# A decoder layer on 8 cores: attention norms moved to ScalarE, loads reissued, engine orders rewritten

**Profiler page.** One profiled execution on the slowest core, in us unless ns is written; L12 is line 12 of the kernel. 1 busy time (PEld: TensorE's weight loads), 2 busy tenths in 40 slices (PEclk: granted clock), 3 DMA queues, 4 the chain that ended last, 5 costly groups with the idle time before them and its releaser, 6 DMA issues. The chain is left out here.

```text
span 164.1 us, 3182 instructions; the slowest of 8 cores (160.4 to 164.1 us)
## 1 busy us (share of the span) xinstructions
PE 127.2 (78%) x1118; PEld 98.0 (60%) x1118; DVE 115.5 (70%) x274; ACT 81.1 (49%) x174; POOL 67.9 (41%) x99
## 2 busy tenths in 40 slices
PE   6569729987999999999999994779585863774360
PEld 6557516543796959788979873547283752662240
DVE  1459997667864939259628669589784677999960
ACT  3364410252593041799472414339698895392211
POOL 8210960491060032017660059001967568920722
PEclk9999975999999999999999997899999598589567
DMA  4699999985000000000000000000000000000001
GB/s 141 134 287 213 142 131 267 315 192 168 5 0 0 0 6 0 0 4 0 0 2 4 2 4 0 0 4 0 0 4 2 0 0 2 4 0 32 0 32 64
DMA packets 11327, 8.87 MB, mean 54 GB/s; under 512 B 1328, under 2 KB 11056, under 8 KB 11312
## 3 DMA queue, kind: packets, MB, share of 16 engines
q1 hardware_dynamic: 10624, 8.28, 20.6%
q10 hardware_dynamic: 688, 0.39, 0.8%
HBM read 8.14 MB, written 0.52 MB: 53 GB/s over the span
## 5 line engine op out<-in xcount | busy, mean ns | idle before, releaser
L446 POOL TENSOR_TENSOR ve<-mv,eps_ln 128x1 f32<-128x1 f32 x12 | 3.8, 318 | 42.9 <-DVE mv L1070 24.4
L1394 PE MATMUL bank<-xt_h,w_h 128*128 128x256 f16 x40 | 12.2, 304 | 7.5 <-issue 3.2
L1503 PEld LDWEIGHTS bank<-v_sb,probT 128*128 128x128 f32 x128 | 15.0, 192 | 2.5 <-issue 1.7
L1503 PE MATMUL bank<-v_sb,probT 128*128 128x65 f32 x128 | 15.6, 275 | 0.0
L671 ACT ACTIVATE probT<-bank 128x512 f32<-128x512 f32 x16 | 8.9, 601 | 12.5 <-PE bank L1491 12.5
L1521 PE MATMUL bank<-wo_w,oT 128*128 128x256 f32 x64 | 14.8, 381 | 0.1
L963 DVE TRANSPOSE_TENSOR_REDUCE tmax<-bank 128x16 f32<-128x512 f32 x16 | 10.5, 692 | 6.1 <-PE bank L1474 6.1
L383 POOL TENSOR_TENSOR qT<-qT,prob2T 128x512 f32<-128x512 f32 x6 | 8.0, 1349 | 14.8 <-DVE prob2T L953 14.8
L728 ACT ACTIVATE stage<-bank,conv_sb 128x128 f32<-128x128 f32 x32 | 12.2, 479 | 2.4 <-PE bank L1394 1.8
L704 ACT ACTIVATE prob2T<-bank 128x512 f32<-128x512 f32 x16 | 8.8, 600 | 8.0 <-PE bank L1592 8.0
L1521 PEld LDWEIGHTS bank<-wo_w,oT 128*128 128x128 f32 x64 | 11.7, 190 | 1.7 <-issue 0.2
(11 more groups left out here) (160 smaller groups left out, 329.6 us busy)
## 6 DMA issues: line engine op xcount, KB each, us to landing
stage<-in_w_t SPq DMA_DIRECT2D x2, 1024.0 KB, 10.4
stage<-in_w_qkv SPq DMA_DIRECT2D x8, 128.0 KB, 6.4
wo_w<-in_w_o SPq DMA_DIRECT2D x1, 1024.0 KB, 17.0
stage<-in_w_qkv SPq DMA_DIRECT2D x2, 256.0 KB, 4.8
ct_in<-in_ctx_t SPq DMA_DIRECT2D x2, 256.0 KB, 6.5
x_in<-in_x SPq DMA_DIRECT2D x1, 512.0 KB, 14.5
out<-x_in SPq DMA_DIRECT2D x4, 128.0 KB, 1.9
xt_in<-in_x_t ACTq DMA_DIRECT2D x2, 128.0 KB, 4.6
```

What stands on the lines that cost most here:

```text
L1394: last = mm(out_, lhsT, rhs, start=(k == 0), stop=(k == n - 1))
L1503: last = mm(bank[A_W[b][u]][:, (h - lo) * (DH + 1):(h - lo + 1) * (DH + 1)], probT[:, b % 2, g, i, :], v_sb[:, b, g, :], start=True, stop= ...
```

**Old kernel.**

- time, median of 3 (lowest, highest): 163.99 us (162.76, 177.77)
- profiled execution: its own time, span of its slowest core: 165.91 us, 164.1 us
- spans of the cores: 160.4 to 164.1 us
- busy: PE, DVE, ACT, POOL: 127.2, 115.5, 81.1, 67.9 us (78, 70, 49, 41%)
- granted TensorE clock, 20 to 40 us: 0.83
- ScalarE copy, 128 x 256 f32: 0.38 us

**Computes.**

```python
x = layernorm(x + self_attention(x))            # 16 query heads, 4 key/value heads of 64, rotary, Wo, bo
x = layernorm(x + cross_attention(x, ctx, mask))  # 16 heads of 16, biases, mask * -1e9
x = layernorm(x + ffn(x))
# layernorm(x) = (x - mean) / sqrt(var + 1e-5), no scale, no shift; x is 32 x 128 x 256
# ffn: h = bit_linear(x, w1); h = silu(depthwise_conv3(h) + b); bit_linear(h, w2), hidden size 1024
# bit_linear: x rounded to 127 steps of its row's largest value, w to -1, 0, 1 by its mean |w|
```

**Modification.** The mean and rstd of an attention norm stay on GpSimd, which now makes a 128 x 1 bias, -mean * rstd; ScalarE then applies scale and bias in one pass. The first loads change queue and order: the first two sequences' x go first on SP, tables early, and the first four query loads go out from ScalarE's queue. On all engines the calls stand in a new order, with new bank tables and waits. The core of the diff:

```diff
 # SP and ACT queues
+            load_x(sp, 0)
             load_kv(0, H * DH)
-            for i in range(HG):
-                load_q(i)
+            sp.dma_start(tab[:, :, :], tables).then_inc(l_tab, 16)
+            for i in range(2, HG):
+                load_q(sp, i)
             load_x(sp, 1)
...
             def load_first():
-                load_x(act, 0)
-                act.dma_start(tab[:, :, :], tables).then_inc(l_tab, 16)
+                for i in range(2):
+                    load_q(act, i)
 # the norms
-            def a_layernorm(b):
-                pool.wait_ge(a_rstd, b + 1)
-                pool.tensor_scalar(x1[:, b, :], res1[:, b % 2, :], mv1[:, b, 0:1], rstd1[:, b, 0:1],
-                                   ALU.subtract, ALU.mult).then_inc(a_x1, 1)
+            def norm_bias(rstd_done, mv, factor, out_, done, value):
+                pool.wait_ge(rstd_done, value)
+                pool.tensor_scalar(out_, mv[:, 0:1], factor, -1.0, ALU.mult, ALU.mult).then_inc(done, 1)
...
+            def normed(out_, in_, nb_done, factor, bias, done, value):
+                act.wait_ge(nb_done, value)
+                act.activation(out_, in_, ACT.Identity, scale=factor, bias=bias).then_inc(done, 1)
+
+            def a_layernorm(b):
+                normed(x1[:, b, :], res1[:, b % 2, :], a_nb, rstd1[:, b:b + 1], nb1[:, b:b + 1], a_x1, b + 1)
+
+            def b_layernorm(b):
+                normed(x2[:, b, :], res2[:, b % 2, :], b_nb, rstd2[:, b:b + 1], nb2[:, b:b + 1], b_x2, b + 1)
 # VectorE's order, its beginning
             pick_partitions()
-            weights_low(0)
             a_tokens_low(0, 0)
             a_tokens_low(0, 1)
+            weights_low(0)
...
+            weights_low(4)
             a_rope(0)
-            weights_low(4)
+            a_tokens_low(1, 0)
+            a_vsum(0, 0)
+            a_tokens_low(1, 1)
+            a_vsum(0, 1)
             a_rope(1)
             weights_low(5)
             a_rope(2)
-            a_tokens_low(1, 0)
-            a_vsum(0, 0)
-            a_tokens_low(1, 1)
             cross_weights_low()
-            a_vsum(0, 1)
...
-            a_negative(1)
-            a_own_blocks(1)
-            a_rope(5)
             a_inverse(0, 0)
 # (a_rope(5) now stands ahead of a_col_max(0, 0))
 # TensorE's order, its beginning
             a_project_q(1, 1)
-            a_project_v(0)
-            turn_mask()
-            a_project_k(1, (t_copied, 1))
-            a_project_q(2, 0, (a_prod, 2))
+            a_project_k(1)
+            a_project_q(2, 0)
+            a_project_v(0, (t_copied, 1))
+            a_project_v(1, (a_prod, 2))
             a_project_q(2, 1, (a_prod, 4))
-            b_project_k(0, (a_prod, 4))
-            a_scores(0, (a_prod, 6), (a_v, 1), (m_copied, 1))
-            b_project_k(1, (a_prod, 8))
-            a_project_v(1, (b_k, 2))
-            a_turn_max(0, (a_prod, 10))
-            a_scores(1, (a_prod, 10), (b_k, 4), (a_v, 2), (a_nmax, 1))
+            a_project_q(3, 0, (a_prod, 4))
+            turn_mask((a_prod, 6))
+            a_project_q(3, 1, (a_prod, 6))
+            b_project_k(0, (a_v, 1))
+            a_scores(0, (a_v, 2), (a_prod, 10), (m_copied, 1))
+            b_project_k(1, (a_prod, 10))
+            b_project_v(0, (b_k, 2))
+            a_turn_max(0, (a_prod, 12))
+            a_scores(1, (a_prod, 12), (b_k, 4), (b_v, 1), (a_nmax, 1))
             a_shift(0)
-            a_project_q(3, 0, (a_exp, 1))
-            a_turn_max(1, (a_exp, 2))
-            a_project_q(3, 1, (a_exp, 3))
...
 # ScalarE's order: the ternary weights of the feed-forward
-            a_exps(3, 1)
-            ternary_round(0)
-            a_exps(3, 2)
-            ternary_round(1)
-            ternary_shift(0)
-            a_exps(3, 3)
-            ternary_shift(1)
...
             b_exps(1, 3)
+            ternary_round(0)
+            a_layernorm(3)
+            c_inputs(0)
+            b_raws(1)
             a_x1s(3)
-            b_raws(1)
+            ternary_round(1)
             b_queries(3)
-            c_inputs(0)
+            b_outT(1)
+            ternary_shift(0)
             b_exps(2, 0)
+            ternary_shift(1)
```

More of the change, by code:

```diff
@@ L45 @@
 LEFT_VECTOR, LEFT_POOL = ((3, 0), (3, 1)), ((0, 0), (0, 1), (1, 0), (1, 1), (2, 0), (2, 1))
[L46 to L51, removed]
+SCALE_VECTOR, SCALE_POOL = ((0, 1), (1, 0), (1, 1), (2, 0), (2, 1), (3, 0), (3, 1)), ((0, 0),)
+K_PROJ = (0, 6)
+Q_PROJ = ((2, 3), (4, 5), (7, 2), (3, 5))
+A_V = (1, 0)
 TABLES_T = 1
[L53 to L74, removed]
+MASK_T = 4
+A_S = ((0, 6, 4, 2), (5, 7, 1, 3), (0, 4, 2, 5), (2, 4, 1, 5))
+A_MAXT = (3, 4, 6, 3)
+A_W = ((0, 6, 0), (7, 1, 7), (2, 0, 5), (4, 2, 4))
+A_OT = ((2, 4, 2), (0, 4, 0), (5, 2, 5), (5, 5, 5))
+A_WO = (6, 4, 0, 1)
+A_X1T = (6, 3, 2, 0)
+B_K = (1, 7)
+B_V = (1, 0)
+B_Q = (3, 6, 1, 1)
+B_S = ((1, 6, 3, 7), (6, 3, 7, 0), (2, 4, 5, 6), (3, 7, 1, 0))
+B_MAXT = (2, 2, 7, 5)
+B_W = (6, 1, 6, 3)
+B_RT = (7, 3, 2, 4)
+B_OT = (7, 0, 5, 6)
+B_WO = (4, 4, 6, 3)
+C_X = (7, 5, 5, 5)
+C_UP = ((2, 4), (1, 0), (4, 7), (6, 2))
+C_TH = ((2, 7), (2, 3), (0, 4), (7, 5))
+C_SPREAD = (2, 1, 1, 0)
+C_DOWN = (6, 3, 4, 3)
+W_TOTAL = 3
 def count(per_batch, b, j):
@@ L291, in decoder_layer, with rows, load_q @@
         block = ctx.enter_context(nc.Block())
+        def rows(w, c):
+            return w.rearrange("(c p) n -> p c n", p=P)
+        def load_q(engine, i):
+            for a in range(2):
+                at = (a * HG + i) * P
+                engine.dma_start(piece(None, 1 + i)[:, :, a * P:(a + 1) * P], rows(w_qkv, KC)[:, :, at:at + P]).then_inc(l_w[1 + i], 16)
         def load_x(engine, z):
@@ L314, in load_kv @@
                 sp.dma_start(piece(None, n), rows(w_qkv, KC)[:, :, lo:lo + 256]).then_inc(l_w[n], 16)
[L316 to L319, removed]
             def load_tokens(dst, src, done):
@@ L526, in c_norm_bias @@
             def c_norm_bias(c):
[L527 to L531, removed]
+                b = FFN[c][0]
+                norm_bias(c_rstd, mv3[:, b, :], rstd3[:, b:b + 1], nb3[:, b:b + 1], c_nb, c + 1)
             def c_scale_h(c, i):
@@ L767, in c_layernorm @@
             def c_layernorm(c):
[L768 to L771, removed]
+                b = FFN[c][0]
+                normed(res3[:, b, :], res3[:, b, :], c_nb, rstd3[:, b:b + 1], nb3[:, b:b + 1], c_out, c + 1)
             load_first()
-            weights_high(0)
             a_tokens_high(0, 0)
             a_tokens_high(0, 1)
+            weights_high(0)
             weights_high(1)
@@ L796, in _ @@
             a_exps(0, 3)
-            ternary_sum(0)
+            ternary_sum(1)
+            a_outT(0, 0)
+            a_outT(0, 1)
+            a_outT(0, 2)
             a_exps(1, 0)
-            ternary_sum(1)
             a_exps(1, 1)
-            a_outT(0, 0)
             a_exps(1, 2)
-            a_outT(0, 1)
             a_exps(1, 3)
-            a_outT(0, 2)
+            a_layernorm(0)
+            a_x1s(0)
+            b_queries(0)
             a_exps(2, 0)
@@ L815, in _ @@
             a_outT(2, 1)
-            a_exps(3, 0)
+            b_exps(0, 0)
             a_outT(2, 2)
-            b_queries(0)
-            a_exps(3, 1)
-            ternary_round(0)
-            a_exps(3, 2)
-            ternary_round(1)
-            ternary_shift(0)
-            a_exps(3, 3)
-            ternary_shift(1)
-            a_x1s(1)
-            b_exps(0, 0)
             b_exps(0, 1)
-            b_queries(1)
+            a_layernorm(1)
             b_exps(0, 2)
-            a_x1s(2)
             b_exps(0, 3)
             b_raws(0)
+            a_x1s(1)
+            b_queries(1)
+            b_outT(0)
+            a_layernorm(2)
+            a_exps(3, 0)
+            a_exps(3, 1)
+            a_exps(3, 2)
+            a_x1s(2)
+            a_exps(3, 3)
+            b_queries(2)
             a_outT(3, 0)
-            b_queries(2)
-            b_outT(0)
             a_outT(3, 1)
+            b_layernorm(0)
             a_outT(3, 2)
@@ L1221, in _ @@
             a_moments(0)
+            a_col_max(2, 0)
+            a_col_max(2, 1)
+            a_inverse(1, 0)
+            a_col_max(2, 2)
+            a_divide(1, 0)
+            a_col_max(2, 3)
+            a_inverse(1, 1)
+            a_divide(1, 1)
+            a_negative(2)
+            a_own_blocks(2)
+            a_inverse(1, 2)
+            a_divide(1, 2)
+            b_mask_scores(0, 0)
+            b_col_max(0, 0)
+            b_mask_scores(0, 1)
+            b_mask_scores(0, 2)
+            a_inverse(2, 0)
@@ L1222, in _ @@
+            b_col_max(0, 1)
+            b_mask_scores(0, 3)
+            a_inverse(2, 1)
+            b_col_max(0, 2)
+            a_inverse(2, 2)
+            b_col_max(0, 3)
+            a_divide(2, 0)
+            a_divide(2, 1)
+            a_divide(2, 2)
+            b_negative(0)
+            b_own_blocks(0)
+            a_residual(1)
+            a_stats(1)
+            a_moments(1)
             a_col_max(3, 0)
```

(117 more changed lines are left out.)

358 lines of the change are left out of this document (121 added, 237 removed).

**Predicted.** Limits: an early TensorE stop behind VectorE, TensorE from 44 to 100 us, then waits alternating between all engines. Gains of 4.2, 1.2 and 0.5 us sum to 5.9 from 164.0, less about 1: 159 us, range 154 to 165.

**Outcome.**

| | before | after |
|---|---|---|
| time, median (lowest, highest) of 4 each, on one chip | 164.32 us (162.76, 177.77) | 172.41 us (171.5, 174.37) |
| profiled execution: own time, span of its slowest core | 165.91, 164.1 us (core 6) | 172.17, 170.3 us (core 2) |
| spans of the cores | 160.4 to 164.1 us | 163.7 to 170.3 us |
| busy: PE, DVE, ACT, POOL | 127.2, 115.5, 81.1, 67.9 us | 131.1, 117.5, 85.2, 57.9 us |

A forecast was written before the change was run, and what follows sets the result against it.

The forecast's parts named there:

- I take off about 1 us: Deduction from the 5.9 us sum: ternary weights' rounding moves from TensorE's busy stretch to the feed-forward's start, meeting some gain.
- The rival named for the other side: Four ternary passes between cross-attention exponentials delay these by 8 us, giving 167 us; chance only for slower by over 2%: 0.15.
- The stop of TensorE at 20.4 us goes: Early in the kernel, TensorE's 3.15 us stop and most of the slow clock behind it should go.
- The first scores' maxima start no earlier: On VectorE, one more rotary call, about 2.7 us, precedes the first scores' maxima, so they start no earlier.
- 4.2 us less where TensorE is the limit: TensorE's later stretch: a query projection (2.9 us) and a cross-attention value projection (about 1.3 us) move into the former gap.
- Earlier x loads, 0.5 us: At the loads of x: loading x earlier may give 0.5 us.
- The norms, 1.2 us: Final chain: GpSimd's 1.22 us pass becomes 0.27 us bias plus 0.4 us ScalarE pass; 0.4 saved, about three times.

**Why the prediction was wrong.**

159 us within 154 to 165 was forecast, and faster; measured were 172.41 us against 164.32, ratio 1.0507 (1.0393 to 1.0621).

**The main cause: two new orders behind the second cross-attention that hold each other.** The shift is the product on TensorE that subtracts the softmax maximum. On the median core everything from the shift of the second cross-attention to the end takes 71.9 us after and 66.1 before; up to that shift the median core is not late (94.7 against 95.1 us). In that stretch the change put the four ternary passes of about 2 us each on ScalarE, and their clamps on GpSimd, among the last cross-attentions, and on TensorE the third cross-attention's shift ahead of the fourth one's scores. With the ternary work alone put back into the middle of the kernel the stretch took 71.3 us (ratio 1.0418), with the scores alone put back ahead of the shift 71.8 us (ratio 1.0406), with both 67.9 us, at 169.05 us and a ratio of 1.0187 (1.0125 to 1.0249). So the pair carries 4.0 of the 5.8 us, and about 5 of the 8.1 us of time (8.1 = 172.41 - 164.32; with both undone 3.05 = 169.05 - 166.0, the kernel before on that chip; by the two intervals the 5 may be 3 to 7). Every core with both undone takes 67.4 to 70.0 us there, every core of the changed kernel over 70.4. Either part alone costs nearly as much as both: the passes, with TensorE's order undone, 3.9 us (71.8 against 67.9), the order, with the passes moved away, 3.4 (71.3). The way of it is in the traces: with either one left in place VectorE waits over 3 us once, for scores that TensorE does late (3.89 us) or for products that wait for exponentials behind a ternary pass (3.03 us); with both undone the wait is 1.17 us. TensorE's clock has a part in it: from 10 to 20 us behind that shift the granted clock was 1.00 on all cores before and 0.56 to 0.92 after; with the ternary work alone put back it fell to 0.54 or 0.55 from 20 to 30 us on six of eight cores, and 2.5 of the 3.1 us gained ahead were lost again; with both undone it stayed at 0.96 to 1.00 on seven of eight cores.

**The step that failed** is "I take off about 1 us", for ternary rounding that moves from TensorE's busy stretch to the start of the feed-forward. It was given without a working, and it was mis-sized. Taking that work out of the busy stretch gains 0.7 us there (52.8 against 53.5 us from the first shift to the second cross-attention's, on cores at full clock). Putting it among the cross-attentions, with the new TensorE order, costs 4.0 us. What cost was not the passes' 8 us on ScalarE but what stood behind them in three in-order queues, VectorE's multiplication under the clamp (0.69 to 2.40 us) among it, and the clock that TensorE lost in the waits. The rival named for the other side, that the four passes hold the exponentials up by their 8 us and give 167 us, had the right place: the passes alone cost 3.9 us of the 8. It left out TensorE's order, which costs nearly as much by itself. A second step failed beside it, the gain in TensorE's stretch counted in full (below).

**The stop of TensorE at 20.4 us goes: right.** It has no such stop between its first projection and 31.5 us. **The first scores' maxima start no earlier: right.** On the slowest core of either kernel the first scores stand at 31.52 us, and the maxima's reductions at 35.67 us after and 33.60 before: they start later.

**4.2 us less where TensorE is the limit, for two projections moved forward: right for the stretch, where the clock holds; wrong as a gain in time.** From the first shift to the second cross-attention's it takes 57.5 us before and 52.8 after on such cores; 0.7 us of the difference is the ternary work, so 4.1 us remain for the two projections. (The 2.9 us read off for one of them also hold a turned maximum of 0.27 us.) But the first shift itself starts 3.2 us later on the median core (40.8 against 37.6 us): the forecast put one more rotary call of about 2.7 us ahead of it and subtracted nothing for that. So on the cores that keep the clock the second cross-attention's shift comes only 1.6 us earlier (93.5 against 95.1 us). With that call put back behind the first maxima it came no earlier (93.5), so what takes the rest of the 4.2 us stays open. The forecast also said nothing of what fills the place the projections came from. TensorE now waits 1.76, 0.54 and 1.20 us around the first maxima, and on four of eight cores the clock falls there (0.65 to 0.76 from 38 to 52 us, 1.00 on all cores before). The fall takes 3.3 to 4.2 us. Since the time is that of the slowest core, the gain is lost for it: the slowest core is 2.1 us late at the second cross-attention's shift.

**Earlier x loads, 0.5 us: wrong.** TensorE's first projection starts 2.1 us later on the median core (10.81 us on the slowest, where it waits for a weight's low half); with the old loads the first shift came 1.1 us earlier. And GpSimd now does x's bias ahead of a half of the context that the first scores wait for: in an edited kernel with this order a late x (32.4 us on one core) has TensorE wait 5.5 us.

**The norms, 1.2 us: not shown; about half the size on the median core.** A pass on ScalarE takes 0.60 us where 0.4 was estimated, and putting the norms back on GpSimd lengthened the stretch behind the second cross-attention's shift by 0.6 us on the median core, while medians of kernels alike there differ by 1.2.

**What stays open.** With both orders undone 1.8 us remain behind the second cross-attention's shift (67.9 against 66.1), unexplained. The front's share of the time, and what decides on which cores the clock falls, are not settled: twelve unused products in the first wait left one core of eight with a fall in one kernel and three in another, but with no product added the falls vary from one to seven, and the time did not improve (169.9 against 169.05 us). The cores with a late x, too, make the slowest core: in five of the nine edited kernels it is the one whose bias of x began last, with its first shift 2.2 to 6.4 us behind the median core; the old place of x's bias was not tried. The late sixth rotary call by itself is no cause: put back, it made the first shift 2.9 us earlier and the second cross-attention's no earlier.

**What to carry to other kernels.**

Where several engines run fixed orders, price an order by what stands behind each call in its own queue, and by the next wait of the engine that is short of time, not by the call's duration. Two orders that hold each other show next to nothing when undone one at a time, so undo them in pairs before clearing either. Work moved forward into a gap leaves a gap where it was: look up there which waits of TensorE it covered, and whether the granted clock survives without it. A stretch that gets shorter is a gain only if it starts no later. On many cores read every core's milestones, since one order can gain on half of the cores and still lose on the slowest; and put nothing that waits for a load ahead of work on the path in an in-order queue.

**What the runs showed of the hardware.**

The granted clock fell on some cores and not on others, in the same execution of the same program: from the first self-attention's shift to the second one's 9.5 us on four cores, 12.8 to 13.7 on the other four. Ahead of it TensorE had waited 1.76, 0.54 and 1.20 us on core 2, which fell, and as long on core 3, which kept 1.00; core 1 fell behind waits of 0.84, 0.60 and 1.20 us. On core 2, 24 products of values and probabilities behind the waits took 4.06 us, on core 3 2.89; the levels are 1.2 and 2.4 GHz, so part of them ran at the lower one. That waits between bursts of products bring the clock down, and that the next burst then starts slow, is what the Trainium skill states (page "TensorE: Matmul & The Clock Gate", section "HAM oscillation — how this bites in real kernels"). The traces agree in part: the fall came behind waits of 1.8 us and less, and the length of the waits does not tell on which cores.

The bias of x, which waits for its load, began between 24.0 and 31.1 us from core to core in one execution of the kernel before, and as late as 32.4 us in an edit of the changed one.

A multiplication of 128 x 512 on VectorE with two SBUF operands took 0.69 us alone and 2.40 us beside a GpSimd pass over 128 x 2048, ending 0.54 us behind it.
